# Attention beside a feed-forward: the weighted sums turned round (exponentials stationary, values and a ones column moving), denominators taken from that column, one feed-forward bank instead of two

## The edit

The exponentials become the stationary operand, 16 tiles of 128x128 a step, and the values the moving one, with a column of ones beside each block's 128: each matmul has 129 columns, and the last is the denominator. The result has the queries on the partitions, so the denominators and the mean square are found along the free axis with small instructions, and the normalised tile is turned back by four transposes (`at`), copied out by VectorE. The accumulators take three banks instead of two; the feed-forward and `at` have one. `esum`, `den`, `r1`, `r2` and `ms` are gone. Each feed-forward group is laid out in whole steps (8+8, 11+11 or 8+7+7 matmuls). The values are loaded with a stride of 130 to leave room for the ones. The ring of exponentials has four places instead of six. At the start of the program the order of the first loads of rows and weights, and of the first layer norms, is shifted slightly (not shown).

```diff
...
-NS = NB + 6
-FF_LATE = 66
-ERING = 6
+NS = NB + 3
+ERING = 4
+VS = 130
+AC = 136
...
-TAIL = {"fold1": 1, "fold2": 2, "split1": 3, "split2": 4, "r1": 5, "r2": 6, "inv1": 6, "inv2": 7, "z": 8, "ms": 9,
-        "rms": 10, "norm": 11}
-TAIL_LAST = {"fold1": 0, "fold2": 0, "split1": 0, "split2": 0, "r1": 1, "r2": 1, "inv1": 2, "inv2": 2, "z": 2, "ms": 3,
-             "rms": 4, "norm": 4}
+TAIL = {"inv": 1, "z": 2, "rms": 3, "norm": 4, "at": 6}
...
+                    ff += [("gate", 2 * c + t, (8, 8)), ("up", 2 * c + t, (8, 8))]
+            ff += [("down", 32 * half + d, None) for d in range(32)]
+        thirds = NB - 2 * (len(ff) - 2)
+        self.groups, self.done = [], []
+        self.early = [[] for _ in range(NS)]
+        self.late = [[] for _ in range(NS)]
+        slot, it = 0, 0
+        for kind, n, runs in ff:
+            if slot < NB:
+                if it < 31 and slot >= 16 * (it + 1) + TAIL["at"]:
+                    self.early[slot].append((len(self.groups), 0, 4))
+                    self.early[slot - 1] += self.late[slot - 1]
+                    self.late[slot - 1] = []
+                    self.groups.append(("at", it))
+                    self.done.append(slot)
+                    it += 1
+                if kind == "down":
+                    runs = (8, 7, 7) if (n + 1) * thirds // 62 > n * thirds // 62 else (11, 11)
+                k = 0
+                for r in runs:
+                    self.late[slot].append((len(self.groups), k, k + r))
+                    k += r
+                    slot += 1
+                self.done.append(slot - 1)
             else:
...
+                self.late[slot].append((len(self.groups), 0, 22))
+                self.done.append(slot)
+                slot += 1
+            self.groups.append((kind, n))
+        assert it == 31 and slot == NB + 2
+        self.late[slot].append((len(self.groups), 0, 4))
+        self.groups.append(("at", 31))
+        self.done.append(slot)
+        self.of = {g: n for n, g in enumerate(self.groups)}
...
     ps_a = ent(nc.psum_tensor("ps_a", [128, 2048], F32))
-    ps_b = ent(nc.psum_tensor("ps_b", [128, 1024], F32))
+    ps_b = ent(nc.psum_tensor("ps_b", [128, 1536], F32))
     ps_d1 = ent(nc.psum_tensor("ps_d1", [128, 512], F32))
-    ps_d2 = ent(nc.psum_tensor("ps_d2", [128, 512], F32))
+    ps_d2 = ps_b.ap()[:, 1024:1536]
...
-    vtb = [at("vt0", 180224, 4096), at("vt1", 86016, 4096)]
-    qtb = [at("qt0", 188416, 1024), at("qt1", 94208, 1024)]
-    eb = at("eb", 96256, ERING * 2048)
-    dacc = at("dacc", 120832, 512, F32)
-    ocp = at("ocp", 122880, 1024, F32)
-    r1b = at("r1b", 126976, 512, F32)
-    r2b = at("r2b", 129024, 512, F32)
+    vtb = [at("vt0", 180224, 32 * VS), at("vt1", 86016, 32 * VS)]
+    qtb = [at("qt0", 188544, 1024), at("qt1", 94336, 1024)]
+    eb = at("eb", 96384, ERING * 2048)
+    ocp = at("ocp", 120960, 8 * 129, F32)
+    z1 = at("z1", 125088, 512, F32)
+    z2 = at("z2", 127136, 512, F32)
+    abf = at("abf", 129184, 512)
...
+            sp.dma_start(out=vtb[h % 2][:].rearrange("q (b d) -> q b d", d=VS)[:, :, 0:128],
+                         in_=v_s[h]).then_inc(kv_in[h % 2], 16)
...
+            gp.memset(vtb[p][:].rearrange("q (b d) -> q b d", d=VS)[:, :, 128:129], 1.0).then_inc(ones_set, 1)
+
...
             it, j = i // 16, i % 16
             vt = vtb[it // 2 % 2]
             pe.wait_ge(e_done, 2 * i + 2)
-            if j == 0 and it >= 1:
-                pe.wait_ge(o_evac, it)
+            if j == 0 and it < 4:
+                pe.wait_ge(ones_set, it // 2 + 1)
             for bb in range(2):
                 b = 2 * j + bb
-                for m in range(2):
-                    e0 = (i % ERING) * 2048 + bb * 1024 + m * 512
-                    mm = pe.matmul(ps_o[:, m * 512:(m + 1) * 512], vt[:, b * 128:(b + 1) * 128], eb[:, e0:e0 + 512],
-                                   start=(b == 0), stop=(b == 31))
+                for a in range(8):
+                    bank, c0 = a // 3, a // 3 * 512 + a % 3 * AC
+                    if b == 0 and a % 3 == 0 and it >= 1:
+                        pe.wait_ge(o_evac, 3 * (it - 1) + bank + 1)
+                    e0 = (i % ERING) * 2048 + bb * 1024 + a * 128
+                    mm = pe.matmul(ps_o[:, c0:c0 + 129], eb[:, e0:e0 + 128], vt[:, b * VS:b * VS + 129],
+                                   start=(b == 0 and a % 3 == 0), stop=(b == 31 and a in (2, 5, 7)))
             mm.then_inc(pv_done, 1)
...
         def group(g, k0, k1):
             kind, n = PL.groups[g]
-            bank = ps_f[PL.bank[g]]
-            if k0 == 0 and PL.before[g] >= 0:
-                pe.wait_ge(f_free, PL.rank[PL.before[g]] + 1)
+            bank = ff_bank(g)
+            if kind == "down" and n == 63:
+                pe.wait_ge(e_done, 2 * NB)
+            elif k0 == 0 and g >= 1:
+                pe.wait_ge(f_free, g - 1 if (kind, n) == ("at", 31) else g)
...
-            elif kind == "den":
-                pe.wait_ge(e_done, 2 * (4 * n + 4))
-                for step in range(2):
-                    for c in range(4):
-                        e0 = ((4 * n + 2 * step + c // 2) % ERING) * 2048 + 1024 + (c % 2) * 512
-                        mm = pe.matmul(bank[32 * c:32 * c + 32, :], ones32[:], eb[:, e0:e0 + 512],
-                                       start=(step == 0), stop=(step == 1), tile_position=(0, 32 * c))
-                mm.then_inc(f_done, 1)
-            elif kind in ("r1", "r2"):
-                hl = hl1 if kind == "r1" else hl2
-                pe.wait_ge(den_lo, 2 * n + (1 if kind == "r1" else 2))
-                pe.matmul(bank[:], ones128[:], hl[:, 0:512], start=True, stop=False)
-                pe.matmul(bank[:], ones128[:], hl[:, 512:1024], start=False, stop=True).then_inc(f_done, 1)
             else:
-                pe.wait_ge(at_dve, 5 * n + 4)
-                pe.matmul(bank[:], ones128[:], sqz[:], start=True, stop=True).then_inc(f_done, 1)
+                pe.wait_ge(at_dve, 7 * (n + 1))
+                for q in range(4):
+                    tr = pe.transpose(ps_at[:, q * 128:(q + 1) * 128], abf[:, q * 128:(q + 1) * 128], ident_b[:])
+                tr.then_inc(f_done, 1)
...
             if i < NB:
                 scores(i)
-            first = 1 if 1 <= i <= NB and i % 4 == 0 else 0
-            for g, k0, k1 in PL.pieces[i][:first]:
+            for g, k0, k1 in PL.early[i]:
                 group(g, k0, k1)
             if 1 <= i <= NB:
                 weighted(i - 1)
-            for g, k0, k1 in PL.pieces[i][first:]:
+            for g, k0, k1 in PL.late[i]:
                 group(g, k0, k1)
...
                 for k in range(KCH):
                     for half in range(2):
+                        if (och, k, half) == (0, 15, 1):
+                            pe.wait_ge(f_free, PL.nth("at", 31))
...
-                    ac.wait_ge(e_sum, i - ERING + 1)
...
+            it = tail_step(i, "inv")
+            if it is not None:
+                ac.wait_ge(o_evac, 3 * (it + 1))
+                if it >= 1:
+                    ac.wait_ge(at_dve, 7 * it)
+                ac.activation(rden[:], ocp[:].rearrange("q (a d) -> q a d", d=129)[:, :, 128], AF.Ln).then_inc(at_act, 1)
+                ac.wait_ge(at_act, 4 * it + 1)
+                ac.activation(rden[:], rden[:], AF.Exp, scale=-1.0).then_inc(at_act, 1)
...
-                ac.wait_ge(at_act, 6 * it + 5)
-                ac.activation(msb[:], msb[:], AF.Exp, scale=-0.5).then_inc(at_act, 1)
+                ac.wait_ge(at_dve, 7 * it + 5)
+                ac.activation(msq[:], msq[:], AF.Ln, scale=1.0 / 128.0, bias=eps_col[:]).then_inc(at_act, 1)
+                ac.wait_ge(at_act, 4 * it + 3)
+                ac.activation(msq[:], msq[:], AF.Exp, scale=-0.5).then_inc(at_act, 1)
...
+            else:
+                if n < SPILLED:
+                    if n >= 2:
+                        ve.wait_ge(at_out[n % 2], 16 * (n // 2))
+                    dst = ast[:, (n % 2) * 512:(n % 2 + 1) * 512]
                 else:
-                    ve.wait_ge(f_free, PL.nth("den", n - 1))
-                    ve.tensor_tensor(dacc[:], bank[:], dacc[:], ALU.add).then_inc(f_free, 1)
-            else:
-                if n >= 1:
-                    ve.wait_ge(at_dve, 5 * n)
-                dst = {"r1": r1b, "r2": r2b, "ms": msb}[kind]
-                ve.tensor_copy(dst[:], bank[:]).then_inc(f_free, 1)
+                    ve.wait_ge(f_done, PL.nth("up", 87))
+                    dst = xn_all[:, (n // 2) * 1024 + (n % 2) * 512:(n // 2) * 1024 + (n % 2 + 1) * 512]
+                ve.tensor_copy(dst, ps_at[:, 0:512]).then_inc(f_free, 1)
...
-            for m, fold, split, hl in ((0, "fold1", "split1", hl1), (1, "fold2", "split2", hl2)):
-                it = tail_step(i, fold)
-                if it is not None:
-                    es = esum[it % 2]
-                    ve.wait_ge(e_sum, 16 * (it + 1))
```

(145 more changed lines are left out.)

88 lines of the change are left out of this document (24 added, 64 removed).

## What the kernel has to compute

```python
s1 = jnp.einsum('bthd,bshd->bhts', q1, k1) * scale
p1 = jax.nn.softmax(s1, axis=-1)
o1 = jnp.einsum('bhts,bshd->bthd', p1, v)
s2 = jnp.einsum('bthd,bshd->bhts', q2, k2) * scale
p2 = jax.nn.softmax(s2, axis=-1)
o2 = jnp.einsum('bhts,bshd->bthd', p2, v)
...
attn = o1 - lam * o2
rms = jax.lax.rsqrt(jnp.mean(attn * attn, axis=-1, keepdims=True) + EPS)
attn = attn * rms * gamma
attn = attn * (1.0 - LAMBDA_INIT)
...
g = jnp.einsum('th,ih->ti', xf, gate_w) * gate_s
u = jnp.einsum('th,ih->ti', xf, up_w) * up_s
hdn = jax.nn.silu(g) * u
out = jnp.einsum('ti,hi->th', hdn, down_w) * down_s
...
x = x + _L0_attn_ref(xn, ...) + _L0_ffn_ref(xn, ...)
```

## Baseline

| | before |
|---|---|
| times of three runs | 3035.49, 3519.18, 3368.2 us |
| profiled execution, its own time | 3032.84 us |
| its span (core 1, the slowest) | 3031.0 us |
| granted TensorE clock, all cores | 0.995 to 0.996 |
| PE busy | 2957.4 us, 98% of the span, 15464 matmuls |
| PEld busy | 1205.2 us, 40% |
| DVE busy | 1681.7 us, 55% |
| ACT busy | 1659.6 us, 55% |
| first and last score matmul | 1080.2 us, 2889.5 us |
| 1140 to 2900 us: PE, DVE, ACT busy | 1730.55, 1292.86, 1290.05 of 1760 us |
| chain of waits | PE 91%, DVE 4%, issue 3%, ACT 1%, DMA 1% |

### Profiler output for the unedited kernel

One profiled execution on the slowest core, in us unless ns is written; L12 is line 12 of the kernel. 1 busy time (PEld: TensorE's weight loads), 2 busy tenths in 40 slices (PEclk: granted clock), 3 DMA queues, 4 the chain that ended last, 5 costly groups with the idle time before them and its releaser, 6 DMA issues.

```text
span 3031.0 us, 47247 instructions; the slowest of 8 cores (3028.3 to 3031.0 us)
## 1 busy us (share of the span) xinstructions
PE 2957.4 (98%) x15464; PEld 1205.2 (40%) x15464; DVE 1681.7 (55%) x2328; ACT 1659.6 (55%) x1903; POOL 108.2 (4%) x209
## 2 busy tenths in 40 slices
PE   5999999999999999999999999999999999999999
PEld 3444444444444433333333333333333333333334
DVE  5555543310000047777778766668778778766631
ACT  3444442221111157777777766677777777766710
POOL 0000000000000000000000000000000000000000
PEclk9999999999999999999999999999999999999999
DMA  7865543341241123233233455343133133454467
GB/s 213 185 155 148 136 101 74 74 98 42 76 91 40 37 72 71 44 63 76 44 70 69 78 128 129 87 105 76 30 77 73 33 78 72 110 126 94 99 148 209
DMA packets 111715, 282.66 MB, mean 93 GB/s; under 512 B 12024, under 2 KB 52344, under 8 KB 103288
## 3 DMA queue, kind: packets, MB, share of 16 engines
q0 software_dynamic: 28800, 111.16, 22.8%
q1 hardware_dynamic: 82680, 168.48, 18.0%
HBM read 324.43 MB, written 66.32 MB: 129 GB/s over the span
## 4 chain that ended last, share of the span: by engine, by line
PE 91%; DVE 4%; issue 3%; ACT 1%; DMA 1%; DVEq 0%; ACTq 0%; SPq 0%; POOL 0%; POOLq 0%
PE ps_a L711 18%; PE ps_d L799 18%; PE ps_a L727 15%; PE ps_b L781 14%; PE ps_d L813 10%; PE ps_a L765 8%; PE ps_a L860 2%; PE ps_d L823 2%; PE ps_b L860 1%; ACT eb L977 1%; PE ps_b L678 1%; DVE esum L1235 1%; DMA wring<-wq 1%; PE ps_d L829 0%; DVE ocp L1204 0%
## 5 line engine op out<-in xcount | busy, mean ns | idle before, releaser
L977 ACT ACTIVATE eb<-ps_a,bias_sb 128x1024 bf16<-128x1024 f32 x1024 | 1083.4, 1110 | 457.4 <-PE ps_a L767 452.2
L799 PE MATMUL ps_d<-xn_all,wgu 128*128 128x512 bf16 x2816 | 667.2, 380 | 1.2 <-DVE uu L1138 0.4
L1235 DVE TENSOR_TENSOR esum<-eb,esum 128x1024 f32<-128x1024 bf16 x480 | 584.2, 1217 | 35.5 <-ACT eb L977 30.2
L711 PE MATMUL ps_a<-xn_all,wring 128*128 128x512 bf16 x2560 | 567.1, 381 | 5.0 <-DMA wring<-wq 3.5
L781 PE MATMUL ps_b<-eb,vt 128*128 128x512 bf16 x2048 | 531.1, 382 | 0.5 <-DVE ocp L1250 0.3
L727 PE MATMUL ps_a<-wvb,xn_all 128*128 128x512 bf16 x2048 | 443.0, 379 | 1.4 <-ACT kraw L899 1.4
L799 PEld LDWEIGHTS ps_d<-xn_all,wgu 128*128 128x128 bf16 x2816 | 275.3, 98 | 334.5 <-issue 6.9
L711 PEld LDWEIGHTS ps_a<-xn_all,wring 128*128 128x128 bf16 x2560 | 246.2, 98 | 292.5 <-issue 11.8
L813 PE MATMUL ps_d<-h_bf,wdn 128*128 128x512 bf16 x1408 | 333.3, 380 | 0.5 <-DVE pout L1145 0.5
L765 PE MATMUL ps_a<-qt,kt 64*128 64x512 bf16 x1024 | 311.4, 382 | 4.5 <-ACT eb L977 3.0
L767 PE MATMUL ps_a<-qt,kt 64*128 64x512 bf16 x1024 | 311.7, 382 | 0.0
(11 more groups left out here) (116 smaller groups left out, 2005.6 us busy)
## 6 DMA issues: line engine op xcount, KB each, us to landing
wgu<-gu POOLq DMA_DIRECT2D x88, 512.0 KB, 8.5
xring<-xt SPq DMA_DIRECT2D x24, 1024.0 KB, 7.2
wdn<-dn POOLq DMA_DIRECT2D x32, 704.0 KB, 8.9
wring<-wk POOLq DMA_DIRECT2D x32, 512.0 KB, 8.9
k_s<-kst SPq DMA_DIRECT2D x64, 256.0 KB, 2.8
kt<-k_s SPq DMA_DIRECT2D x64, 256.0 KB, 4.8
v_s<-vst SPq DMA_DIRECT2D x32, 512.0 KB, 2.9
vt<-v_s SPq DMA_DIRECT2D x16, 1024.0 KB, 8.3
```

The costliest lines, as they stand in the source:

```text
L711: mm = pe.matmul(dst, wring[:, ws + eo * 2048 + k * 128:ws + eo * 2048 + (k + 1) * 128], xn_all[:, x0:x0 + 512], start=(k == 0), stop=(k = ...
L799: mm = pe.matmul(bank[:], wgu[:, w0 + k * 128:w0 + (k + 1) * 128], xn_all[:, k * 1024 + t * 512:k * 1024 + (t + 1) * 512], start=(k == 0), ...
L977: ac.activation(eb[:, e0:e0 + 1024], ps_s[:, bb * 1024:(bb + 1) * 1024], AF.Exp, bias=bias_sb[:, h:h + 1], scale=0.125).then_inc(e_done, 1)
L1235: ve.tensor_tensor(es[:], eb[:, e0:e0 + 1024], es[:], ALU.add).then_inc(e_sum, 1)
```

## Timing with the edit

Faster: a run takes 3.4% less time than it did.

The kernel after took 2930.3 us (2929.1 to 2931.8) where the kernel before took 3033.2 to 3035.5: 104 us less, a ratio of 0.9657 with a 95% interval of 0.9645 to 0.9669. Most kernels here also have runs in which a die's cores ran at a lower granted clock, up to 3.5 ms long; the ranges given leave them out, though the mildest of them (3071 us for the kernel before, 3058 and 3066 us for one variant) widen some of the intervals.

The account below looks back on a forecast made before the run. TensorE was taken to bound the kernel in the attention steps. 131 us removed, less 17 and 11 added, plus 2 for the tail, is 105 us off 3033: 2928 us, between 2898 and 2985.

Parts of the forecast that it names:

- The denominator matmuls of every fourth step: On TensorE in the attention steps: 128 groups at 0.55 us each go, 70 us saved.
- The matmuls by ones behind each tile: On TensorE: 160 matmuls for two denominators and the mean square, a quarter of 0.87 us each, 35 us saved.
- Idle time ahead of them: TensorE idle ahead of the matmuls with a matrix of ones, 7.5 and 18.6 us: 26 us saved.
- The weighted sum: Sixteen matmuls of 129 columns at 56 ns, 0.90 us a step against 0.87: 17 us added over 512 steps.
- The rival of a full weight load of 97 ns per matmul: Weighted steps: 97 ns instead of 56, 8192 times, adds 336 us, about 3264 us; chance of slower 0.08.
- The transposes: 32 sets of four on TensorE, with a short wait for the copy behind them, 0.3 to 0.4 us each: 11 us added.
- The single bank: Feed-forward evacuation, an estimated 1.3 us, expected to fit under scores and weighted sum (0.6 and 0.9 us); VectorE loses 1.2 us additions.
- The tail: After the last attention step: a few us shorter, counted as 2 us saved.

## Looking back

### Why the prediction was right in size, and which of its terms were off

The forecast was 2928 us, 105 us off; measured were 2930 us and 104 off. The main cause is the one it named: TensorE bounds the attention steps, and 111 us of its start-to-start time were matmul groups that the change makes needless. With the denominator matmuls left out, and what VectorE did with their results, the kernel before took 2939 us (94 less); with the matmuls by ones behind each tile left out alone, 2965 us (68 less), each with what it drags along in waits. Against that, taking 584 us of additions off VectorE alone gave 12 us, and turning the weighted sum alone cost 12 us.

- The denominator matmuls of every fourth step, forecast 70 us from 128 times 0.55: the starts in the trace sum to 70.2. Right.
- The matmuls by ones behind each tile, two for each denominator and one for the mean square, forecast 35 us from their count at the rate of a long stream: the trace of before has 40.8. A group of one or two matmuls that stands between other work cost more here than its columns.
- Idle time ahead of them, forecast 26 us to vanish: it did, and TensorE's idle time between the first score matmul and the output projection went from 32 to 11 us (read on a core whose matmul records are complete), since the single bank and the transposes brought some 9 us of new waits (3.3 behind the copy of the turned tile, 5.6 behind the emptying of `down` groups). The forecast had room for a few of them in the term of the transposes.
- The weighted sum, forecast 17 us at 56 ns a matmul (0.90 less 0.87 us over 512 steps is 15; the 17 is a slip): the medians are 0.919 for 0.874 us a step, 57 ns a matmul and 23 us. The rival of a full weight load of 97 ns per matmul, 336 us more, is refuted by 0.92 us for sixteen. The rate came from a burst of 16 transposes, and it held through 8192 matmuls.
- The transposes, forecast 11 us with their wait: without them the kernel after took 15 to 18 us less. This term was a third too small: 7.5 us are the transposes, as forecast, and the rest is waits, ahead of the transposes for a bank that is not yet empty and behind them for VectorE's copy. A short wait had been allowed for, about 3 us; it was 8 to 10.
- The single bank, forecast to have room because VectorE loses its additions: right as to VectorE, and the reason is the part that carries. With the additions put back the kernel after took 2975 us, 45 more. I expected 15 at most there, and VectorE was still busy for only 63% of the steps (1116 of 1781 us); the loss comes in a few steps of each tile, where the normalising chain and an addition stand ahead of the emptying of the bank, be it of a feed-forward group or of the turned tile. TensorE's idle time is 48 us there against 11.
- The tail, forecast 2 us beside the rest: between the end of the steps and the output projection TensorE was idle 6.0 us before (19.4 less 13.4 busy) and 0.7 after. But 5.6 of the 6.0 are waits ahead of matmuls by ones, which the forecast had already counted in its 26 us, so the term of its own has next to nothing to stand for.

So what the change adds was too small by some 12 us (23 for 17, and 15 to 18 for 11), and what it removes by about as much (111 us of groups for 105; the rest is waits that went, of which some were too short to count as idle). That the sum came within 3 us is partly this cancelling, and so luck. What stays open is how the 24 us beyond the denominators' own matmuls split between TensorE's freer schedule and the 175 us of copies and folds that VectorE lost with them: no run took away only one of the two. Nor did a run change the number of banks alone.

### What to carry to other kernels

Where TensorE is the bound, a sum over the partitions by a matrix of ones costs its columns plus the waits of a small group at a fixed place. A column of ones beside an operand that moves anyway costs one column in 129 (8 us here) and the turning of the product (15 us by TensorE's starts), where the turning leaves the total of columns alone. Before one gives up a second PSUM bank, don't look at the evacuating engine's mean load but at the longest chain of its work that can stand ahead of an evacuation: here an addition of 1.2 us a step, worth 12 us in the kernel with two banks, cost 45 us in the one with a single bank. That the bank is the reason is read from TensorE's waits, not from a run that changed it alone. And two waits that are taken away by either of two cuts are worth their time once: the two kinds of ones matmuls were worth 94 and 68 us alone, while their matmul groups are 111 us together and all idle time of TensorE beside them was 32 us.

### What the runs showed of the hardware

- A new 128x128 stationary tile for every 129 moving columns streamed at 57 ns a matmul through all 8192 of them, at a granted clock of 0.998 (2.4 GHz level), though one weight load lasts 98 ns; a weighted sum of four times 512 columns took 218 ns a matmul: 4% more per column. The Trainium skill, "TensorE: Matmul & The Clock Gate", section "Back-to-back issue gap", gives 81 ns for 128 and 131 ns for 512 columns in a sustained stream, and about 56 and 216 ns isolated; in this case the sustained streams have what it gives for isolated matmuls.
- The values are now loaded into rows that leave room for the ones. The profile has 4096 more DMA packets of 4 KB and some 2070 fewer of 8 KB, and the time from issue to landing of 1 MB went from 8.3 to 12.0 us (median). TensorE waited for none of these loads:

```profile
vt<-v_s SPq DMA_DIRECT2D x16, 1024.0 KB, 12.0
```
